# A Mamba-2 mixer on one core: xs made ahead of L times G, and L from one exponential pass over sums that are loaded in blocks of 32

### What does this kernel compute?

```python
xs, A = x * dt, -exp(A_log) * dt                  # per head
# chunks of consecutive tokens, a = cumsum(A) inside a chunk
L       = exp(segment_sum(A))                     # L[i,j] = exp(a[i]-a[j]) for j <= i, otherwise 0
G       = einsum('cihn,cjhn->hcij', C, B)
Y_diag  = einsum(G * L, xs)
states  = einsum(B, exp(a[last] - a), xs)         # one state per chunk
# states carried from chunk to chunk: S[c] = exp(a[last]) * S[c-1] + states[c]
Y_off   = einsum(C, S, exp(a))
y = (Y_diag + Y_off + D*x) * silu(gate)           # then a group norm and out_proj
```

### What does the change do?

VectorE makes xs ahead of L times G. Ab is laid out in four blocks of 32 positions of a chunk, and loaded by four DMAs from a scratch of the same layout: the partitions of block q take only the blocks from q on, 62.5% of the elements; the blocks below are set to -1e30 once. L is one exponential of a[i]-a[j], chunk by chunk, with no Relu, and L times G clamps it at one. The small exponentials (w_st, dec) stand between the two heads. The copy of the first state moves from VectorE to ScalarE, behind e2's exponential, and the recurrence is eight scalar_tensor_tensor instructions on half-tiles in place of four tensor_tensor ones. VectorE does the recurrence ahead of the third tap of the convolution. At a group's end the exponentials no longer wait among the preparations of the output.

```diff
@@ sync
             def load_ab(n):
-                e.wait_ge(l_relu, done(n))
+                e.wait_ge(l_ok[HPT - 1], done(n))
                 e.wait_ge(dec_ok, done(n))
                 e.wait_ge(wexp_ok, done(n))
-                e.dma_start(Ab[:, :, :], acum_scr[ds(n * HPT, HPT), :].partition_broadcast(P)).then_inc(s_ab, 16)
+                for q in range(IB):
+                    e.dma_start(Ab[q * IW:(q + 1) * IW, :, q:IB, :],
+                                acum_blk[ds(n * HPT, HPT), q:IB, :].partition_broadcast(IW)).then_inc(s_ab, 16)
@@ tensor, off
-                e.wait_ge(rec, done(5 * (n + 1)))
+                e.wait_ge(s0_ok, done(n + 1))
+                e.wait_ge(rec, done(2 * (n + 1)))
@@ scalar
-            def decay_args(n):
+            def decay(n):
                 e.wait_ge(acol_ok, done(n + 1))
-                e.wait_ge(s_ab, 16 * (n + 1))
+                e.wait_ge(s_ab, 16 * IB * (n + 1))
                 e.wait_ge(pe_diag, done(n))
                 for h in range(HPT):
                     for c in range(CH):
-                        a = e.activation(L[:, h, c, :], Ab[:, h, c * P:(c + 1) * P], ACT.Relu,
-                                         bias=a_col[:, c, h:h + 1], scale=-1.0)
-                a.then_inc(l_relu, 1)
-
-            def decay_exps(n):
-                e.wait_ge(rec, done(5 * n))
-                e.activation(dec[:, :, :], Ab[:, :, P - 1::P].rearrange("p h c -> p c h"), ACT.Exp).then_inc(dec_ok, 1)
-                e.wait_ge(wexp_ok, done(n + 1))
-                e.wait_ge(xsd_ok, done(n))
-                e.activation(w_st[:, :, :], w_exp[:, :, :], ACT.Exp).then_inc(wst_ok, 1)
-                e.wait_ge(l_relu, done(n + 1))
-                for h in range(HPT):
-                    e.activation(L[:, h, :, :], L[:, h, :, :], ACT.Exp, scale=-1.0).then_inc(l_ok, 1)
+                        a = e.activation(L[:, h, c, :].rearrange("p (q i) -> p q i", i=IW), Ab5[:, h, :, c, :], ACT.Exp,
+                                         bias=na_col[:, c, h:h + 1])
+                    a.then_inc(l_ok[h], 1)
+                    if h == 0:
+                        e.wait_ge(wexp_ok, done(n + 1))
+                        e.wait_ge(xsd_ok, done(n))
+                        e.activation(w_st[:, :, :], w_exp[:, :, :], ACT.Exp).then_inc(wst_ok, 1)
+                        e.wait_ge(rec, done(2 * n))
+                        e.activation(dec[:, :, :], ends, ACT.Exp).then_inc(dec_ok, 1)
+
+            def first_state(n):
+
+                e.wait_ge(pe_st, done(n + 1))
+                e.wait_ge(pe_off, done(n))
+                e.activation(S[:, :, 0, :], pw_st[:, :, 0, :], ACT.Copy).then_inc(s0_ok, 1)
...
                     decay_start(n - 1)
+                    first_state(n - 1)
                     tanh_x(m, n, g + 1)
                     split_z(m + 1)
                     tanh_z(m, j, g * CH)
-                    decay_args(n)
-                    decay_exps(n)
+                    decay(n)
@@ vector
-                    e.wait_ge(l_ok, done(HPT * n + h + 1))
-                    e.tensor_tensor(L[:, h, :, :], L[:, h, :, :], G[:, :, :], ALU.mult).then_inc(gl_ok, 1)
+                    e.wait_ge(l_ok[h], done(n + 1))
+                    e.scalar_tensor_tensor(L[:, h, :, :], L[:, h, :, :], 1.0, G[:, :, :], ALU.min, ALU.mult).then_inc(gl_ok, 1)
@@ vector, recur
                 e.wait_ge(dec_ok, done(n + 1))
-                d4 = dec[:, :, :].rearrange("p (b c) h -> p b c h", b=BATCH)
...
-                decayed(1, pw_st[:, :, 0, :])
-                e.tensor_copy(S[:, :, 0, :], pw_st[:, :, 0, :]).then_inc(rec, 1)
-                e.wait_ge(rec, done(5 * n + 1))
-                e.tensor_tensor(S[:, :, 1, :], S[:, :, 1, :], pw_st[:, :, 1, :], ALU.add).then_inc(rec, 1)
-                e.wait_ge(rec, done(5 * n + 3))
-                decayed(2, S[:, :, 1, :])
-                e.wait_ge(rec, done(5 * n + 4))
-                e.tensor_tensor(S[:, :, 2, :], S[:, :, 2, :], pw_st[:, :, 2, :], ALU.add).then_inc(rec, 1)
+                e.wait_ge(s0_ok, done(n + 1))
+                for c in range(1, NST):
+                    if c > 1:
+                        e.wait_ge(rec, done(2 * n + c - 1))
+                    for b in range(BATCH):
+                        for h in range(HPT):
+                            d = slice(h * HD, (h + 1) * HD)
+                            i = e.scalar_tensor_tensor(S[:, b, c, d], S[:, b, c - 1, d], dec[:, b * CPB + c, h:h + 1],
+                                                       pw_st[:, b, c, d], ALU.mult, ALU.add)
+                    i.then_inc(rec, 1)
@@ vector, the inner loop
+                    x_dt(n)
                     times_g(n, g)
-                    x_dt(n)
-                    taps_x(m)
+                    taps_x(m, (0, 1))
                     recur(n)
+                    taps_x(m, (2,))
                     silu_x(m)
                     silu_z(n + 1, j)
                     y_carried(n)
                     y_direct(n)
```

More of the change, by code:

```diff
@@ L43 @@
 TAPS = 4
+IB = 4
+IW = P // IB
 EPS = 1e-5
@@ L78, in build @@
         acum_scr = nc.dram_tensor("acum_scr", [HEADS, TOK], F32).ap()
+        acum_blk = nc.dram_tensor("acum_blk", [HEADS, IB, CH * IW], F32).ap()
         hT_hi = sb("hT_hi", [P, KH, TOK], F32R)
@@ L103, in build @@
         mix = ExitStack()
-        Ab = sb("Ab", [P, HPT, TOK], stack=mix)
+        Ab = sb("Ab", [P, HPT, IB, CH * IW], stack=mix)
         xT = sb("xT", [P, TOK], stack=mix)
@@ L114, in build @@
         dt_tok = sb("dt_tok", [P, CH, HEADS], stack=mix)
-        a_tok = sb("a_tok", [P, CH, HEADS], stack=mix)
+        na_tok = sb("na_tok", [P, CH, HEADS], stack=mix)
         e2 = sb("e2", [P, CH, P], stack=mix)
@@ L122, in build @@
         wo_lo = sb("wo_lo", [P, TPG, HID], F32R, stack=mix)
-        a_col = sb("a_col", [P, CH, HPT], stack=mix)
+        na_col = sb("na_col", [P, CH, HPT], stack=mix)
         w_exp = sb("w_exp", [P, CH, HPT], stack=mix)
@@ L202, in build @@
         th_z = sem("tanh_z_ready")
-        l_relu = sem("L_exponent_ready")
-        l_ok = sem("L_ready")
+        blk_ok = sem("acum_by_blocks_ready")
+        ab_low = sem("Ab_below_blocks_set")
+        l_ok = [sem("L_first_head_ready"), sem("L_second_head_ready")]
         dec_ok = sem("chunk_decay_ready")
@@ L226, in build @@
         rec = sem("state_step")
+        s0_ok = sem("first_state_ready")
         gl_ok = sem("L_times_G_ready")
@@ L297, in x_decayed @@
             i.then_inc(xsd_ok, 1)
+        Ab5 = Ab[:, :, :, :].rearrange("p h q (c i) -> p h q c i", i=IW)
+        ends = Ab5[:, :, IB - 1, :, IW - 1].rearrange("p h c -> p c h")
         block = ctx.enter_context(nc.Block())
@@ L338, in _ @@
             e.dma_start(acum_scr, y[:, 4, :]).then_inc(s_scr, 16)
-            e.wait_ge(s_scr, 16)
+            e.wait_ge(blk_ok, done(1))
+            e.dma_start(acum_blk.rearrange("h q n -> h (q n)"), y[:, 5, :]).then_inc(s_scr, 16)
+            e.wait_ge(s_scr, 32)
+            e.wait_ge(ab_low, done(IB - 1))
             def load_ab(n):
-                e.wait_ge(l_relu, done(n))
+                e.wait_ge(l_ok[HPT - 1], done(n))
                 e.wait_ge(dec_ok, done(n))
                 e.wait_ge(wexp_ok, done(n))
-                e.dma_start(Ab[:, :, :], acum_scr[ds(n * HPT, HPT), :].partition_broadcast(P)).then_inc(s_ab, 16)
+                for q in range(IB):
+                    e.dma_start(Ab[q * IW:(q + 1) * IW, :, q:IB, :],
+                                acum_blk[ds(n * HPT, HPT), q:IB, :].partition_broadcast(IW)).then_inc(s_ab, 16)
             def load_e2(n):
@@ L379, in _ @@
             group(GROUPS - 1, True)
-            e.wait_ge(l_relu, done(TILES))
+            e.wait_ge(l_ok[HPT - 1], done(TILES))
             e.wait_ge(dec_ok, done(TILES))
@@ L718, in _ @@
             for s in (h_hi_ok, wdt_hi_ok, wx_hi_ok, wz_hi_ok, wo_scaled, wo_hi_ok, dt_exp, a_exp, tap0, tap0c, th_x, th_c,
-                      th_z, l_relu, l_ok, dec_ok, wst_ok, e2_ok, y_skip, yhi_ok, yhi_early, ysq_ok, m_xhi, m_bhi, m_fhi, m_hi1, m_hi3, m_hi2, m_th, m_ghi):
+                      th_z, blk_ok, *l_ok, dec_ok, wst_ok, s0_ok, e2_ok, y_skip, yhi_ok, yhi_early, ysq_ok, m_xhi, m_bhi, m_fhi, m_hi1, m_hi3, m_hi2, m_th, m_ghi):
                 e.sem_inc(s, 1)
@@ L858, in _ @@
             first_tap(0, 0)
+            e.wait_ge(dt_cp, done(3))
+            e.activation(y[:, 5, :].rearrange("p (q c i) -> p c q i", q=IB, i=IW),
+                         y[:, 4, :].rearrange("p (c q i) -> p c q i", q=IB, i=IW), ACT.Copy).then_inc(blk_ok, 1)
             tanh_x(0, 0, 0)
@@ L866, in _ @@
             tanh_x(1, 0, 1)
-            decay_args(0)
-            decay_exps(0)
+            decay(0)
             def group(g, last):
@@ L904, in group @@
                         first_tap_c(g + 1)
-                    if not last and c == 1:
-                        decay_exps(n)
                     if not last and c == 2:
@@ L1157, in _ @@
```

(23 more changed lines are left out.)

### Where does the old version spend its time?

How to read it: one execution, slowest core, us unless ns; L and a number is a source line. 1 busy time by engine, 2 the same in 40 slices (tenths; PEclk the granted TensorE clock), 3 DMA queues, 4 the chain that set the end, 5 groups by cost and what they waited for, 6 DMA issues and landing times.

```text
span 1940.0 us, 33260 instructions
## 1 busy us (share of the span) xinstructions
PE 1792.6 (92%) x10359; PEld 1486.4 (77%) x10359; DVE 1506.6 (78%) x1505; ACT 1150.4 (59%) x2125; POOL 786.9 (41%) x696
## 2 busy tenths in 40 slices
PE   5998999899998999899989999999989998699998
PEld 4777787778877787778777877778777877578877
DVE  7888868887887868886898688886888688884444
ACT  2687737773777547773878377654777377632221
POOL 1365215541555135531664155513553165333310
PEclk8999999999999999999999999999999999899999
DMA  4334214330434033411433043403342143302210
GB/s 143 120 122 122 66 44 132 111 114 5 133 100 143 19 91 107 137 65 43 130 113 114 5 134 112 132 16 92 115 128 65 44 136 108 96 11 72 77 32 38
DMA packets 68294, 173.98 MB, mean 90 GB/s; under 512 B 9168, under 2 KB 20720, under 8 KB 60080
## 3 DMA queue, kind: packets, MB, share of 16 engines
q1 hardware_dynamic: 68272, 173.69, 29.7%
HBM read 171.04 MB, written 2.62 MB: 90 GB/s over the span
## 4 chain that ended last, share of the span: by engine, by line
PE 38%; issue 22%; DVE 15%; ACT 10%; DMA 7%; POOL 6%; DVEq 1%; SPq 1%; ACTq 1%; POOLq 0%
DMA e<-acum_scr 7%; ACT L L769 4%; PE pd L538 4%; PE pd L540 4%; PE pd L539 4%; DVE u L989 3%; PE px L439 3%; PE px L441 3%; PE px L440 3%; POOL yt L1402 3%; PE pz L439 3%; PE pz L440 3%; PE pz L441 3%; PE pw L504 2%; DVE ysum L1097 2%
## 5 line engine op out<-in xcount | busy, mean ns | idle before, releaser
L1023 DVE TENSOR_TENSOR L<-L,G 128x1024 f32<-128x1024 f32 x128 | 272.3, 2166 | 117.9 <-ACT L L781 117.9
L769 ACT ACTIVATE L<-Ab,a_col 128x128 f32<-128x128 f32 x1024 | 306.4, 390 | 13.1 <-POOL a_col L1389 8.8
L989 DVE SCALAR_TENSOR_TENSOR u<-px,convx,u 128x1022 f32<-128x1022 f32 (+2 forms) x216 | 275.3, 1274 | 19.1 <-DVE u L989 9.9
L439 PE MATMUL pz<-hT_hi,wz_hi 128*128 128x512 f32 (+1 forms) x664 | 274.2, 413 | 0.9 <-DVE u L989 0.9
L439 PE MATMUL px<-hT_hi,wx_hi 128*128 128x512 f32 (+1 forms) x664 | 267.8, 403 | 0.9 <-DVE u L989 0.8
L441 PE MATMUL pz<-hT_hi,wz_lo 128*128 128x512 f32 (+1 forms) x664 | 261.4, 394 | 0.0
L441 PE MATMUL px<-hT_hi,wx_lo 128*128 128x512 f32 (+1 forms) x664 | 261.3, 393 | 0.0
L440 PE MATMUL pz<-hT_lo,wz_hi 128*128 128x512 f32 (+1 forms) x664 | 260.2, 392 | 0.0
L440 PE MATMUL px<-hT_lo,wx_hi 128*128 128x512 f32 (+1 forms) x664 | 259.9, 391 | 0.0
L1379 POOL TENSOR_TENSOR wz_lo<-wz_raw,wz_hi 128x512 fp32r<-128x512 f32 x73 | 116.2, 1592 | 258.4 <-ACT wz_hi L730 258.4
L538 PE MATMUL pd<-wo_hi,y_hi 128*128 128x512 f32 x512 | 204.5, 399 | 2.1 <-DVE y_lo L1085 2.1
(11 more groups left out here) (167 smaller groups left out, 3798.6 us busy)
## 6 DMA issues: line engine op xcount, KB each, us to landing
Ab<-acum_scr SPq DMA_DIRECT2D x64, 1024.0 KB, 8.5
e<-acum_scr SPq DMA_DIRECT2D x128, 256.0 KB, 7.3
wx_raw<-in_wpair SPq DMA_DIRECT2D x73, 256.0 KB, 3.0
wz_raw<-in_wpair SPq DMA_DIRECT2D x73, 256.0 KB, 3.1
wo_raw<-in_wo SPq DMA_DIRECT2D x64, 256.0 KB, 2.6
wx_raw<-in_w1T SPq DMA_DIRECT2D x10, 256.0 KB, 2.9
wz_raw<-in_w3T SPq DMA_DIRECT2D x10, 256.0 KB, 2.9
wo_raw<-in_w2T SPq DMA_DIRECT2D x10, 256.0 KB, 2.9
```

The source lines that it names most:

```text
L439: e.matmul(ps[0:rows, b, :], w_hi[:, k, 0:rows], hT_hi[:, k, t], start=(k == 0), stop=False)
L769: a = e.activation(L[:, h, c, :], Ab[:, h, c * P:(c + 1) * P], ACT.Relu, bias=a_col[:, c, h:h + 1], scale=-1.0)
L989: e.scalar_tensor_tensor(u3[:, :, back:LEN], ps[:, :, 0:LEN - back], w(TAPS - 1 - back), u3[:, :, back:LEN], ALU.mult, ALU.add).then_inc(s ...
L1023: e.tensor_tensor(L[:, h, :, :], L[:, h, :, :], G[:, :, :], ALU.mult).then_inc(gl_ok, 1)
```

### How fast was the old version?

| | |
|---|---|
| time, median of 3 runs | 1940.79 us (1933.47 to 1950.07) |
| span of the profiled execution | 1940.0 us |
| TensorE / VectorE / ScalarE / GpSimd busy | 92% / 78% / 59% / 41% of the span |
| L times G on VectorE, L1023 | x128, 272.3 us, mean 2166 ns, idle before 117.9 us |
| Relu into L on ScalarE, L769 | x1024, 306.4 us, mean 390 ns |
| e2's exponential on ScalarE, L785 | x64, 67.7 us, idle before 209.0 us, ended by the DMA |
| Ab's load, 1024 KB | x64, median 8.5 us to landing |
| e2's loads, 256 KB each | x128, median 7.3 us to landing |
| the recurrence's five instructions in one middle pass | first start 730.15, last end 732.14 us |
| projection matmuls, one start to the next | 0.23 us |

### What was predicted before the run?

A loop over e's load was to bound the middle passes: 18.2 - 2.1 + 3.6 = 19.7 us against 18.8, +43 us over about 48 passes, some 8 us back from first passes; 1975 us, range 1890 to 2025.

### Did it help?

The kernel now needs 5.7% more time.

The changed kernel takes 2054.74 us (median of 4 runs, 2048.34 to 2057.39) against 1940.74 us: a ratio of 1.057, interval 1.054 to 1.061. It is slower by 114 us, 30 us above the top of the range.

What follows compares the result with a forecast made beforehand.

Steps and rivals of the forecast that it cites:

- The loop, as the prediction put it: Middle passes, from Ab's issue over e's landing to the next: 2.1 us shorter, 3.3 and 0.3 us longer.
- the pass that the 1.5 us were added to: Middle pass: 18.2 - 2.1 + 3.6 = 19.7 us, set against 18.8 us over about 48 passes, +43 us.
- the sum stopped at the middle passes: Whole kernel: +43 us from about 48 middle passes, some 8 us back from first passes, no other term.
- 8 us back from the first pass of each group: First pass of each group: finds e already landed, so these passes give back some 8 us in the kernel.
- Making xs before L times G takes that wait away: TensorE's wait for xsd in middle passes, 10.2 us a group, some 85 us in the kernel, goes away.
- TensorE's wait would move to the states of the product with C: Middle passes: TensorE's wait moves from xsd to the states of the product with C; no size given.
- VectorE's cheaper product: L times G on VectorE gets cheaper but lies off the loop that sets the pass; no size given.
- The rival of a fast e2: Middle passes: e lands 5.5 us after first issue, TensorE binds at 17.5 us, about 1875 us; faster by over 1% 0.28.

### Why the prediction had the way right and the size wrong

**The main cause.** The change puts the convolution's third tap behind the recurrence on VectorE, and xT's tanh needs that tap. So everything behind the tanh (L, the next load of Ab, the next load of e2) waits for the recurrence. Ab and e2 are the two broadcast loads of the sums, for L and for the carried part. With the three taps ahead of the recurrence again, and all else of the change kept, the kernel took 1924.4 us instead of 2054.7 us; with only this order put into the kernel before, that took 2094.7 us instead of 1940 us. The rest of the change, without the late tap, was worth 0.7%.

**What made the recurrence late.** Two links held it at about the same time. The copy of the first state stood behind e2's exponential on ScalarE, so behind e2's landing: in one pass e2 landed at 772.57, the copy began at 773.53, the recurrence at 774.04, the third tap at 775.71 and the tanh at 777.01 us. And xsd (the decayed inputs of the states, made by GpSimd) was slow, 1.81 us instead of 0.83 us an instruction, so the states ended at 772.46, just as late. Taking away one link alone gave little: 32 us with the copy ahead of e2's exponential (2022.8 us), 12 us with xsd at 0.83 us again, by two taps ahead of L times G (2042.6 us). Both taken away gave 106 us (1948.5 us), still with the tap behind the recurrence.

**The loop, as the prediction put it: right.** It held that a loop over e2's load is as long as the pass, that the smaller Ab shortens it by 2.1 us, that copy, recurrence and third tap lengthen it by 3.3 us and the small exponentials by 0.3 us, 1.5 us more in all. The traces bear out each link. As medians over the passes in which ScalarE waited for e2, it landed 8.1 us after Ab's first issue where it had been 10.3, the tanh of xT began 4.4 us after that where it had been 1.0, and Ab was issued again 7.6 us later where it had been 7.5: 1.4 us more in all. The mean middle pass went from 18.8 to 20.2 us.

**The first step that failed: the pass that the 1.5 us were added to.** The prediction added them to one loop of 18.2 us, read off one pair of rows, got 19.7 us and compared this with the mean pass of 18.8 us. So only 0.9 us a pass went into the sum, 43 us for 48 passes. The middle passes took 69 us more; the predicted 1.5 us, added to the 18.8, would have made 72.

**The second step that failed: the sum stopped at the middle passes.** For the rest it had only 8 us back from the first pass of each group. Measured, the first passes took 4 us more, and from the last turn of a group to the next group it was 41 us in seven groups, for which the sum had no term. Half of these, 20 us, lie between the last turn and the first output product. There the recurrence and the third tap stand in the same way, and with the tap put back this stretch fell from 21.7 to 18.6 us, against 18.4 before. Part of it shows as TensorE's wait of 1.1 to 1.8 us for wo_lo, the low half of the output weights, which GpSimd makes; the kernel before and the one with the tap put back have no such wait.

The other half lies in the output stretch, 60.1 us against 57.2. In each of the seven groups VectorE stood 3.2 us (0.4 us at most before) until ScalarE, busy with L, had rounded the last piece of y for the output product, and TensorE then waited 3.3 us for ysum, the sum of squares that VectorE makes behind it, where it had waited 0.6 to 1.6 us before. Behind that wait the granted clock was 0.50 to 0.62 for 3.5 us in six of the seven groups, and in none before; the seventh group's stretch was 0.8 us shorter than most of the others. With the tap put back VectorE stood 0.6 us, TensorE waited 1.8 us, the clock behind it was low in four of seven groups, and the stretch was 58.3 us. Why VectorE still stood longer there than before is open: the new order of ScalarE's work at the group's end was not tried by itself, and the kernel before with only xs moved ahead has 57.9 us there.

So the direction was forecast for the right reason. The total of +35 us was too small because 0.6 us a pass were lost between two readings of the pass, and because the group's end was left out.

**"Making xs before L times G takes that wait away": wrong.** TensorE's wait for xsd rose from 87.9 to 123.5 us. L times G, with both inputs in SBUF, now ran beside xsd and two xsd instructions took 3.59 us instead of 1.6. With only xs moved ahead in the kernel before, its wait for xsd did fall to 35.5 us, but one of 67.5 us for the recurrence took its place, and the kernel was 0.6% slower. The prediction did see that TensorE's wait would move to the states of the product with C, and that wait was there, 26.1 us in the changed kernel.

**VectorE's cheaper product.** The prediction set it off the path. In the changed kernel there was no saving: L times G as scalar_tensor_tensor took 2372 ns on average against 2166 ns as tensor_tensor, as it ran beside GpSimd's y product and xsd. The shortest took 1.21 us in both kernels, and with the third tap put back the mean was 1532 ns. So its time went by what ran beside it. How much of the loss came from it was not tried by itself.

**The rival of a fast e2.** The faster outcome, about 1875 us, asked for e2 to land 5.5 us after Ab's first issue. It took 8.1 us, so the 17.5 us a pass that the prediction gave TensorE by itself never became the limit.

### What carries over to other kernels?

When an instruction is moved behind another on one engine, ask what waits for the moved one on the other engines: here a tap of 1.3 us, moved behind a recurrence that it has nothing to do with, tied the next tile's loads to this tile's states and cost 130 us. Find the loop that goes through loads and buffers, and not only the engine that is 92% busy, and then sum its change over every stretch in which it stands, the group's end included. Where two late links end together, taking one away shows almost nothing; the pair has to be tried.

### What did the runs show of the hardware?

- VectorE and GpSimd held each other up when both read SBUF. xsd took 0.83 us an instruction beside taps whose one input is in PSUM, and 1.81 us beside L times G with two inputs in SBUF; L times G took 5.04 us for two beside the y product and xsd, where the shortest single one took 1.21 us. The Trainium skill, "SBUF — State Buffer", section "Who interferes with whom", says that a VectorE instruction with two SBUF inputs contends with a GpSimd instruction that reads SBUF, and one with at most one SBUF input, outside certain modes, does not. The traces agree, and show it for scalar_tensor_tensor too: it is the operation of L times G here, and of the taps.
- With the late tap alone, the granted clock was 0.99 while TensorE waited 2.74 us for xsd and 0.63 in the 4.6 us behind that wait, so mostly at 1.2 GHz; the 12 products of the states took 2.93 us there and 1.60 us at the full clock. The length of a wait alone did not tell. At the group ends of the changed kernel the 3.5 us behind a wait of 3.3 us for ysum had a granted clock of 0.50 to 0.62 six times and 1.00 once. With the tap put back, those behind a wait of 1.8 us had 0.51 to 0.58 four times and 1.00 three times. Over the kernel with the late tap alone the mean clock was 0.948, against 0.985 before.
- Four loads of 256, 192, 128 and 64 KB took 1.87 us to issue where the single one of 1024 KB took 0.33 us. With 62.5% of Ab's bytes, e2 behind them landed 8.1 instead of 10.3 us after Ab's first issue (medians; 8.2 and 9.8 us in the passes shown).
